# The first stage of a two-stage kernel written out pair by pair, with twelve input slots instead of eight

**Profiler page.** The page is one execution under the profiler, slowest core; times in us unless marked ns, Lnnn a source line. Parts: engine busy times, 40 slices in busy tenths (PEclk is TensorE's granted clock), DMA queues, the critical chain, the costliest instruction groups (busy, mean ns, idle before and its releaser), DMA issues.

```text
span 620.5 us, 17218 instructions
## 1 busy us (share of the span) xinstructions
PE 579.8 (93%) x5744; PEld 411.1 (66%) x5745; DVE 436.9 (70%) x745; ACT 402.6 (65%) x703; POOL 443.9 (72%) x550
## 2 busy tenths in 40 slices
PE   6987999999898988389999999999999999999996
PEld 4222333332432322189999999999999999999995
DVE  5575778877687877347777777777777777777774
ACT  4898999898676777145555566655555665555553
POOL 3828999999989000228888888888888888888880
PEclk9998999999999999879999999999999999999999
DMA  6796989998979997765787788887777887777743
GB/s 183 230 303 202 310 286 318 286 320 286 295 202 309 295 312 204 240 239 176 212 222 214 216 226 227 221 219 208 219 207 223 223 224 224 212 212 214 217 127 137
DMA packets 63387, 145.83 MB, mean 235 GB/s; under 512 B 9323, under 2 KB 30582, under 8 KB 63350
## 3 DMA queue, kind: packets, MB, share of 16 engines
q1 hardware_dynamic: 62806, 145.10, 78.2%
q10 hardware_dynamic: 544, 0.27, 0.2%
HBM read 75.93 MB, written 67.27 MB: 231 GB/s over the span
## 4 chain that ended last, share of the span: by engine, by line
PE 65%; DMA 17%; SPq 10%; issue 3%; DVE 2%; ACT 2%; ACTq 0%; DVEq 0%
PE psum L1207 20%; DMA x_scratch<-xt 12%; PE psum L1184 11%; PE psum L1216 10%; PE psum L1159 9%; PE psum L1113 5%; PE psum L1189 3%; SPq L318 3%; PE psum L1101 3%; SPq L333 3%; PE psum L1166 2%; DMA xt<-in_x_dram 2%; SPq L313 2%; DVE xt L920 1%; SPq L325 1%
## 5 line engine op out<-in xcount | busy, mean ns | idle before, releaser
L1207 PE MATMUL psum<-toep,xs 128*128 128x256 f16 (+1 forms) x1536 | 158.8, 246 | 0.0
L736 ACT ACTIVATE hid<-psum,bias_all 128x1024 f32<-128x1024 f32 x128 | 135.5, 1109 | 30.0 <-PE psum L1103 29.9
L788 ACT ACTIVATE state<-psum 128x128 f16<-128x128 f32 x192 | 53.3, 278 | 144.3 <-PE psum L1184 128.7
L1207 PEld LDWEIGHTS psum<-toep,xs 128*128 128x128 f16 x1536 | 131.9, 98 | 10.5
L1113 PE MATMUL psum<-hid,w_sb 128*64 128x512 f32 x512 | 125.3, 607 | 8.6 <-DVE xt L920 4.3
L920 DVE SCALAR_TENSOR_TENSOR xt<-psum,b_col,xt 128x1024 f32<-128x1024 f32 x64 | 82.1, 1283 | 64.1 <-PE psum L1113 64.0
L959 DVE SCALAR_TENSOR_TENSOR xs<-psum,xs 128x512 f16<-128x512 f32 x128 | 88.5, 691 | 53.7 <-ACT xs L777 53.7
L486 POOL TENSOR_TENSOR gen<-far_u,near_c 128x512 f32 (+2 forms) x66 | 69.2, 1048 | 61.7 <-issue 56.8
L1101 PE MATMUL psum<-xs,w_tab 64*128 64x512 f16 x384 | 97.0, 387 | 12.6 <-ACT hid L736 12.3
L1184 PE MATMUL psum<-xs,in_tab 128*128 128x128 f16 x1152 | 96.3, 220 | 1.0 <-DVE xs L959 0.7
L1103 PE MATMUL psum<-xs,w_second 64*128 64x512 f16 x384 | 97.0, 388 | 0.0
(11 more groups left out here) (155 smaller groups left out, 767.1 us busy)
## 6 DMA issues: line engine op xcount, KB each, us to landing
xt<-in_x_dram SPq DMA_DIRECT2D x64, 512.0 KB, 5.2
x_scratch<-xt SPq DMA_DIRECT2D x128, 256.0 KB, 4.0
out_dram<-xt SPq DMA_DIRECT2D x64, 512.0 KB, 3.0
xt<-x_scratch SPq DMA_DIRECT2D x62, 512.0 KB, 5.3
toep<-k_halves SPq DMA_DIRECT2D x64, 128.0 KB, 6.0
w_second<-w_tab SPq DMA_DIRECT2D x64, 32.0 KB, 4.8
xt<-x_scratch SPq DMA_DIRECT2D x2, 448.0 KB
ws_raw<-in_L_cond_W_sess_dram ACTq DMA_DIRECT2D x1, 256.0 KB, 4.0
```

The lines of the kernel that those rows point to most:

```text
L736: nc.scalar.activation(hid[:, s % 2, j, :], flat(hid_banks(s, j)), ACT.Gelu, bias=bias_all[:, bass.ds(2 * p + j, 1)], scale=UNSCALE).then_ ...
L1207: M(y[:, 0:CHUNK - b * P], u_halves[u][:, s % 2, PER * c + b, :], toep[:, s % NT, half, b * P:CHUNK], start=c % 2 == 0 and b == 0 and n == ...
```

**Starting point.**

- median of 3 runs: 624.38 us (623.34 to 625.44)
- the profiled execution: 622.38 us
- its span: 620.5 us
- mean granted clock: 0.986
- PE / DVE / ACT / POOL busy: 93% / 70% / 65% / 72%
- 16 DMA engines, mean rate: 235 GB/s

**Task.**

```python
# x: (128, 64, 1024) f32; itok_B_0_7 picks one of 8 sessions for each of the 128 rows
xm = x * cmask[:, :, None]
h = jnp.einsum('bct,bch->bht', xm, W_sess[session_ids]) + b_sess[session_ids][:, :, None]
h = jax.nn.gelu(h, approximate=False)
out = jnp.einsum('bht,hs->bst', h, W2) + b2[None, :, None]
x = x + out * tmask[:, None, :]
...
# second layer: causal convolution over t with one kernel K for each of the 64 channels
K = 2.0 * jnp.einsum('hn,hnl->hl', Ct, jnp.exp(dtA[:, :, None] * jnp.arange(length))).real
y = irfft(rfft(u, n=2 * L) * rfft(K, n=2 * L)[None])[..., :L] + u * D[:, None]
x = x + y * mask[:, None, :]
```

**Change tried.** The first stage is written out for all 64 pairs on every engine, so every slot, address and count of it but the weight offset is a constant. There are twelve input slots. The load of x for pair p + 10 waits for the store of pair p - 2. High halves are made two pairs ahead, as the low halves are; DVE, where it makes one, makes it just before the low half of the same pair. The addition is done in two halves of 512 columns, one for each PSUM bank; `output` counts each bank and waits for each bank's addition by itself. For the first two channels of the second stage the rows of the last four pairs are copied from the slots; for channels 0 to 2 the rows of the first 56 pairs are loaded from pair 58 on, for channels 3 and 4 behind pair 63, and for channels 2 to 4 the rest follows after the last store. The mask of the second stage is made after its first splits. The second stage's slots are the last eight of the twelve (`XO + s`).

```diff
...
     NX = 8
+    XS = 12
+    XO = XS - NX
...
-        xt = sb("xt", [P, NX, T], F32)
+        xt = sb("xt", [P, XS, T], F32)
...
+        def parts_of(h):
+
+            return 6 if h < EARLY else 2 if h < PARTED else 1
+
+        PARTED = 5
...
+        def by_dve(p):
+
+            return p >= SHARE_PAIR and p % 2 == 1
+
+        def act_halves(p):
+
+            return p + 1 if p < SHARE_PAIR else SHARE_PAIR + (p - SHARE_PAIR) // 2 + 1
+
+        def dve_halves(p):
+
+            return (p - SHARE_PAIR) // 2 + 1
+
+        def stored(p):
+
+            return x1_stored[p % XS], 32 * (p // XS + 1)
...
+            def load_x(p):
+                sp.dma_start(xt[:, p % XS, :], x[2 * p:2 * p + 2].rearrange("b c t -> (b c) t")).then_inc(x_loaded[p % XS], 16)
...
+            def store_x1(p):
 
                 for j in range(2):
-                    sp.dma_start(x1_dram[:, bass.ds(2 * p + j, 1), :].rearrange("c b t -> (c b) t"),
-                                 xt[j * H:(j + 1) * H, slot, :]).then_inc(x1_stored[slot], 16)
+                    sp.dma_start(x1_dram[:, 2 * p + j:2 * p + j + 1, :].rearrange("c b t -> (c b) t"),
+                                 xt[j * H:(j + 1) * H, p % XS, :]).then_inc(x1_stored[p % XS], 16)
...
+            def stage1():
+                for p in range(PAIRS):
+                    if p % NX == 1 and p + NX - 1 < PAIRS:
+                        at = offsets(p + NX - 1, NX)
+                    if p == K_PAIR + 2:
+                        turn_kernel()
+                    sp.wait_ge(x1_ready, 2 * p + 2)
+                    if p >= PAIRS - 2:
                         for h in range(EARLY):
-                            copy_rows(h, PAIRS - 1, s)
-                    store_x1(p, s)
-                    if not (last and s > 0):
-                        nxt = (s + NX - 1) % NX
-                        if not (first and s == 0):
-                            sp.wait_ge(x1_stored[nxt], 32 * (i + (1 if s > 0 else 0)))
-                            load_x(p + NX - 1, nxt)
-                            load_w(nxt, at[s])
-                    if last and 0 < s <= NT:
-                        load_toeplitz(s - 1, s - 1)
-                    if last and 3 <= s < 3 + EARLY:
-                        sp.wait_ge(x1_stored[s - 3], 32 * STEPS)
-                        load_rows(s - 3, 0, 2 * (PAIRS - NX))
-                    if last and s == NX - 2:
-                        for n in range(EARLY, s):
-                            sp.wait_ge(x1_stored[n], 32 * STEPS)
+                            copy_rows(h, p)
+                    store_x1(p)
+                    q = p + XS - 2
+                    if p >= 2 and q < PAIRS:
+                        sp.wait_ge(*stored(q - XS))
+                        load_x(q)
+                    if p >= 1 and p + NX - 1 < PAIRS:
+                        load_w(p + NX - 1, at[(p - 1) % NX])
+                    if p == SPLIT_PAIR + 2:
+                        store_kernel()
+                    if PAIRS - NX - NT <= p < PAIRS - NX:
+                        if p == PAIRS - NX - NT:
+                            sp.wait_ge(s_kstored, 64)
+                        load_toeplitz(p - (PAIRS - NX - NT), p - (PAIRS - NX - NT))
+                    if p == PAIRS - 6:
+                        for n in range(PAIRS - XS, PAIRS - NX):
+                            sp.wait_ge(*stored(n))
+                    if p >= PAIRS - 6 and p - (PAIRS - 6) < EARLY + 1:
+                        load_rows(p - (PAIRS - 6), 0, 2 * (PAIRS - NX))
+                    if p == PAIRS - 3:
+                        for n in (PAIRS - 4, PAIRS - 3):
+                            for h in range(EARLY):
+                                copy_rows(h, n)
+                    if p == PAIRS - 2:
+                        for n in range(PAIRS - NX, PAIRS - 4):
+                            sp.wait_ge(*stored(n))
                         for h in range(EARLY):
-                            load_rows(h, 2 * (PAIRS - NX), 2 * (PAIRS - 2))
-                            copy_rows(h, PAIRS - 2, s)
+                            load_rows(h, 2 * (PAIRS - NX), 2 * (PAIRS - 4))
+                    if p == PAIRS - 1:
+                        for h in range(EARLY + 1, PARTED):
+                            load_rows(h, 0, 2 * (PAIRS - NX))
...
-            for s in range(3, NX):
-                load_x(s, s)
-                load_w(s, at[s])
+            for p in range(3, NX):
+                load_x(p)
+                load_w(p, at[p])
             sp.dma_start(len_i[:], conv_lens.rearrange("(b a) -> b a", a=1)).then_inc(s_lens, 16)
-            stage1_step(0, True, False)
-            with sp.Fori(1, K_STEP) as i:
-                stage1_step(i, False, False)
-            stage1_step(K_STEP, False, False, midway=turn_kernel)
-            for i in range(K_STEP + 1, SPLIT_STEP + 1):
-                stage1_step(i, False, False)
-            store_kernel()
-            for i in range(SPLIT_STEP + 1, STEPS - 1):
-                stage1_step(i, False, False)
-            sp.wait_ge(s_kstored, 64)
-            stage1_step(STEPS - 1, False, True)
-
+            for p in range(NX, XS):
+                load_x(p)
+            stage1()
...
-            for s in range(NX):
-                sp.wait_ge(x1_stored[s], 32 * STEPS)
-            for s in range(EARLY, NX):
-                if s == NX - 2:
-                    for h in range(EARLY):
-                        sp.wait_ge(c_loaded[h], 64)
-                load_channel(s, s)
+            for p in range(PAIRS - 4, PAIRS):
+                sp.wait_ge(*stored(p))
+            for h in range(EARLY, PARTED):
+                load_rows(h, 2 * (PAIRS - NX), 2 * PAIRS)
+            for h in range(PARTED, NX):
+                load_channel(h, h)
...
-            def step(i, first, last, with_kernel=False):
-                for s in range(NX):
-                    p = i * NX + s
+            def stage1(begin, end):
+                for p in range(begin, end):
                     act.wait_ge(h_ready, p + 1)
-                    if not (first and s < 2):
-                        act.wait_ge(o_ready, p - 1)
+                    if p >= 2:
+                        act.wait_ge(o_ready, 2 * p - 2)
                     for j in (1, 0):
                         act.sem_inc(act_passed, 1)
-                        nc.scalar.activation(hid[:, s % 2, j, :], flat(hid_banks(s, j)), ACT.Gelu,
-                                             bias=bias_all[:, bass.ds(2 * p + j, 1)],
+                        nc.scalar.activation(hid[:, p % 2, j, :], flat(hid_banks(p, j)), ACT.Gelu,
+                                             bias=bias_all[:, 2 * p + j:2 * p + j + 1],
                                              scale=UNSCALE).then_inc(gelu_done, 1)
-                        if with_kernel and s == 0 and j == 1:
+                        if p == K_PAIR and j == 1:
                             evacuate_kernel()
-                    over, slot = divmod(s + AHEAD + 1, NX)
-                    if not (last and over) and not by_dve(i + over, slot):
-                        split_hi(i + over, slot, first and not over)
+                    if p + AHEAD < PAIRS and not by_dve(p + AHEAD):
+                        split_hi(p + AHEAD)
...
-            for s in range(AHEAD + 1):
-                split_hi(0, s, True)
+            for p in range(AHEAD):
+                split_hi(p)
             act.wait_ge(s_bias, 1)
-            step(0, True, False)
-            for i in range(1, TRIG_STEP):
-                step(i, False, False)
+            stage1(0, TRIG_PAIR)
...
-            def add_mlp(i, s, masked):
-                p = i * NX + s
-                dve.wait_ge(o_ready, p + 1)
+            def add_mlp(p, masked):
+                s = p % XS
                 if not masked:
-                    V.scalar_tensor_tensor(out=xt[:, s, :], in0=flat(mlp_banks), scalar=b2_col[:, 0:1],
-                                           in1=xt[:, s, :], op0=ALU.add, op1=ALU.add).then_inc(x1_ready, 1)
+                    for half in range(2):
+                        cols = slice(half * HALF, (half + 1) * HALF)
+                        dve.wait_ge(o_ready, 2 * p + half + 1)
+                        V.scalar_tensor_tensor(out=xt[:, s, cols], in0=mlp_banks[:, half, :], scalar=b2_col[:, 0:1],
+                                               in1=xt[:, s, cols], op0=ALU.add, op1=ALU.add).then_inc(x1_ready, 1)
...
-            def step(i, last, masked):
-                for s in range(NX):
-                    over, slot = divmod(s + AHEAD, NX)
-                    if not (last and over):
-                        split_lo(i + over, slot)
-                    over, slot = divmod(s + AHEAD + 1, NX)
-                    if not (last and over) and by_dve(i + over, slot):
-                        split_hi(i + over, slot)
-                    add_mlp(i, s, masked)
+                V.tensor_tensor(xt[:, s, :], xt[:, s, :], tmp[:], ALU.add).then_inc(x1_ready, 2)
 
```

(104 more changed lines are left out.)

85 lines of the change are left out of this document (33 added, 52 removed).

**After the run.** The kernel now needs 2.7% less time.

| | before | changed |
|---|---|---|
| median | 623.86 us (620.03 to 625.44, 4 runs) | 606.29 us (603.88 to 607.42, 4 runs) |
| the profiled execution, and its span | 622.38, 620.5 | 607.42, 605.6 |
| mean granted clock | 0.986 | 0.986 |

The ratio is 0.9734, with an interval from 0.9693 to 0.9774: 17.6 us less by the medians, 14.9 us between the two profiled spans. The forecast was 612 us, with a range of 604 to 620.

What follows compares the result with a forecast made beforehand. The prediction took PE to bound most of the first stage, at 3.4 us a pair, with further loss to late inputs and the seam. 624.4 - 5.5 (late inputs) - 8 (seam) + 1.5 (loop, DVE) = 612.4 us; range 604 to 620.

Steps and rivals of the forecast that it cites:

- The first stage is bound by PE; one pair costs it 3.4 us: First stage: PE bounds most of its length, at 3.4 us a pair, read from the spacing of the gelus.
- Late inputs give back 5.5 us, by twelve slots and a load that waits for the store two back: First stage, second half: PE idles 6.7 us in three stretches behind stores, issues and loads; 5.5 us of it should go.
- The new seam gives 8 us: Between the stages: only an issue and a 1.75 us copy follow the last addition, which begins a bank earlier; 8 us gained.
- the 11.3: Between the stages: us from the last addition, over at 253.2 us, to the second stage's first matmul at 264.5 us.
- the 6.7 us taken for a wait: Between the stages: the part of the 11.3 us counted as a wait for a store, beside 1.75 us of row copy.
- the picture of the prediction: Between the stages: the last addition is followed by an issue and a copy of 1.75 us only.
- High halves two ahead and DVE's own load cost 1.5 us: First stage: a closed loop of high halves, and DVE's own work from pair 40 on, lose 1.5 us.
- The loop that the prediction added up to 6.7 us for two pairs: First stage: gelu 2.1, high half 1.15, low half 1.5, hidden layer 1.5, waits 0.4 us, against PE's 6.8.

**Why the prediction was right in its direction and wrong in two of its steps.**

The forecast was 612 us, 12 us less than before; the change gave 606.29 us, 17.6 us less by the medians, inside the range of 604 to 620. It was inside because a term that was left out (a ring of waits, worth 9.5 us between the traces) and a term that was far too large (the passage to the second stage, 8 us in the forecast and 1.9 us between the traces) mostly cancelled. That was luck.

Some words first. The beat is the time from the start of one pair's output matmuls to the start of the next pair's; undisturbed it was 3.41 us before and is 3.27 us in the changed kernel. Other long beats are those above it, apart from the ones that hold the tables and the kernel products. The seam is the time from the last output matmuls of the first stage to the first transpose of the second. The lead of a load of x is the time from its issue to the high half made from it, as a median over the pairs 20 to 61.

**The main cause of the gain** is two bounds of the first stage that lay close together and that the change lifts both. One is a ring over the only two PSUM banks of the output layer: output matmuls 1.94 us, addition 1.28 us, two hand-overs (0.04 and 0.15 us), 3.41 us a pair. The addition by banks opens it, and the beat falls to 3.27 us, PE's own work. The other is the supply of x. The lead was 5.7 us before, where a load took 5.2 us to land, and ACT waited 13.3 us for loads; in the changed kernel the lead is 19.7 us and ACT never waits for one. The addition by banks put alone into the kernel before gave 621.42 us beside 622.69 (ratio 0.9986, 0.9956 to 1.0015): the beat was 3.27 us, but the other long beats lost 13.9 us in place of 8.7 and the seam took 13.9 us in place of 11.2. In the changed kernel the two parts were undone singly and together. With the addition in one piece again it took 614.14 us, with the old rule for loads (seven pairs ahead, behind the store of the pair before) 613.61 us, with both undone 618.4 us, against 606.29 us. As ratios to the kernel before these are 0.9891, 0.9856, 0.992 and 0.9734: what is left with both undone gives about 5 us, the two parts put onto that give about 2 us (loads) and 4 us (banks) singly and 11.6 us together. The 2 us are within the intervals of the runs.

**"The first stage is bound by PE; one pair costs it 3.4 us": wrong, and the largest miss.** The 3.4 us were read off the spacing of the gelus, with PE near 98% busy from 60 to 150 us, and taken for work. But the gap between the last hidden matmul and the output matmuls (start to start) was 0.45 us before and is 0.30 us in the changed kernel. The missing 0.15 us a pair was the wait for the addition, too thin to show in PE's busy share. One row on the page of the kernel before did show a part of it; in it L1113 is the output matmuls and L920 the addition, and the last numbers are the idle time of PE in front of them:

```profile
L1113 PE MATMUL psum<-hid,w_sb 128*64 128x512 f32 x512 | 125.3, 607 | 8.6 <-DVE xt L920 4.3
```

The ring was worth 8.6 us over 63 beats and 0.9 us at the last, between the traces. The last beat, which holds no hidden layer, was 3.41 us before and is 2.40 us in the changed kernel: before, the ring alone set it. The page "Perfetto Trace Analysis" of the Trainium skill, section "Matmuls", says that independent matmul groups should rotate through PSUM banks so that reading out one overlaps the next group's matmuls; the trace agrees: with bank-wise hand-over the addition overlaps the output matmuls, 3.27 against 3.41 us. Its section "Optimization Strategy" says that a gap that repeats on the engine that should be full can mean too little buffer space; this one repeated 3.4 us apart.

**"Late inputs give back 5.5 us, by twelve slots and a load that waits for the store two back": the waits did go, and had to; the rule for loads is only a part of why.** Together with the loss put at 1.5 us (below) the net forecast was 5.5 - 1.5 = 4.0 us; between the traces the other long beats lost 8.7 us before and 5.1 us after, 3.6 us. But with the addition in one piece and the old rule for loads both back, ACT waited for no load of x, the lead was 11.0 us and these beats lost 3.7 us, so at the long beat the waits were gone without the new rule. About 3.8 us of that lead come from the high halves, which are made two pairs ahead and no longer three: with three ahead again in the changed kernel the lead was 15.9 us in place of 19.7. The prediction booked these high halves as a loss alone. At the short beat the rule counts: with the old one the lead was 8.6 us, ACT waited 3.9 us for loads, and the kernel took 613.61 against 606.29 us. Not all of these 7 us are late loads, as in the profiled execution the granted clock was at 0.5 for 3.4 us at three places where it stayed at 1.0 in the changed kernel, which made three groups of output matmuls 4.6 us longer.

**"The new seam gives 8 us": wrong.** Three errors. First, the addition taken for the last, over at 253.2 us, was that of pair 62. The last ran later, as these lines of the timeline of the kernel before show:

```profile
251.89 1.28 DVE L920 SCALAR_TENSOR_TENSOR xt<-psum,b_col,xt 128x1024 f32<-128x1024 f32 x1 [2.12 <-PE psum L1113]
255.30 1.28 DVE L920 SCALAR_TENSOR_TENSOR xt<-psum,b_col,xt 128x1024 f32<-128x1024 f32 x1 [2.12 <-PE psum L1113]
```

The chain of waits had left the last pair aside because SP was still held by a store, and so it hid that 3.4 us of the 11.3 lay under work that stays. Second, the 6.7 us taken for a wait are the way of a store from its issue to its landing; SP stood waiting for 3.7 us of them. Third, that wait was replaced by issues. SP and PE in the changed kernel (L327 stores, L413 row copies, L409 loads of rows, L1142 the first transposes):

```profile
240.84 3.80 SPq L413 DMA_DIRECT2D xt<-xt  x6
244.69 1.14 SPq L327 DMA_DIRECT2D x_scratch<-xt  x2
246.00 1.46 SPq L409 DMA_DIRECT2D xt<-x_scratch  x2
247.51 1.10 SPq L413 DMA_DIRECT2D xt<-xt  x2
...
249.57 1.75 PE L1142 MATMUL psum<-ident,xt 128*128 128x128 f32 x7 [6.11 <-DMA xt<-xt]
```

The last addition was over at 242.96 us (241.35 + 1.61), but SP had six row copies, two stores and two loads to issue first and got to the copies of the last pair at 247.5 us. The seam fell from 11.2 to 9.3 us. With the old way of filling put back into the changed kernel it was 8.7 us and the time 604.65 us (ratio to before 0.9732, with the new seam 0.9734). There SP waited 1.8 us for stores of the last pairs in place of 3.7; the last load of x is issued ten pairs before the end and no longer seven, which may be why, but no run shows it. In the changed kernel the new recipe itself gave nothing. At a longer beat it is worth something: with the addition in one piece, so with one pair every 3.48 us, SP was in time, the first transpose came 2.6 us after the last addition (8.0 us before) and the seam took 5.9 us. There the picture of the prediction, an issue and a copy behind the last addition, held. With the old rule for loads besides, the transpose came 4.7 us after the addition and the seam took 8.0 us. In the changed kernel, at the shorter beat, SP was late.

**"High halves two ahead and DVE's own load cost 1.5 us": about right, and not resolved in the times.** The loop that the prediction added up to 6.7 us for two pairs was held against 6.8 us of PE, where PE needs 2 x 3.27 = 6.54 us, so it closes a little. With the high halves three ahead again the scattered beats of 3.35 to 3.5 us vanished (the other long beats lost 2.8 us, down from 5.1), but the time was 606.21 us, the same. DVE held its beat: from 202 to 233 us it was busy for 27.69 of 31 us and PE for all 31.

**What stays open.** With both main parts undone the written-out kernel was still 4.9 us faster than the kernel before (ratio 0.992, 0.9892 to 0.9948), although its beat of 3.48 us costs it 4.3 us more. Between the traces the other long beats lost 5.0 us less and the seam 3.2 us less. Two parts can stand behind the smaller loss in long beats, and no run separates them at the old rule for loads: the written-out form, with SP's addresses as constants, and the high halves two ahead. The lead rose from 5.7 to 11.0 us; by the 3.8 us above most of it is the high halves. The DMA rate from 60 to 150 us does not decide it either: it was 300 GB/s in the loops, 311 written out with the old rule and 313 in the changed kernel, and both parts differ between the first two. Also open is why the ring closes at 3.48 us written out and at 3.41 us in loops: the addition began 0.10 us after the output matmuls ended and not 0.04 us.

**What to carry to other kernels.**

An engine that is 98% busy can still be paced by a ring through a buffer that it shares with its reader: add up write, hand-over, read and hand-over, and compare with the spacing of the groups before calling the spacing work. A group that has no other work before it, such as the last one, shows the ring bare. Where two bounds lie within some per cent of each other, try the cures together, as each alone may show nothing. Compare the time from a load's issue to its first use with the time that it takes to land: making the use later lengthens it as well as issuing the load sooner does. Before pricing the end of a stage from the chain of waits, find the last instruction of the stage in the timeline, and count the issue time of every DMA that takes the place of a wait.

**What the runs showed of the hardware.**

A DVE instruction of one shape took very different times while POOL worked. In the kernel with the old rule for loads a low half took 3.78 us, where the median was 1.35 us up to 198 us, while POOL worked, and where it was 1.28 us once POOL had stopped; POOL was in a row of tensor-tensor operations on SBUF. In the changed kernel a high half of DVE took 2.47 us there, against 0.74 us once POOL had stopped (L898 is this high half, L907 the low half, L1088 the hidden layer):

```profile
186.31 2.47 DVE L898 TENSOR_SCALAR xs<-xt,channel_scale 128x1024 f16<-128x1024 f32 x1
...
187.60 0.63 POOL L493 TENSOR_TENSOR gen_t<-far_v,near_s 128x256 f32<-128x256 f32 x1
...
190.64 0.38 PE L1088 MATMUL psum<-xs,w_tab 64*128 64x512 f16 x1 [1.99 <-DVE xs L907]
```

It cost one beat of 5.3 us. The page "SBUF — State Buffer" of the Trainium skill, section "Who interferes with whom", says that a DVE instruction with two SBUF inputs contends with a POOL instruction that reads SBUF, and one in a two-port mode with POOL at large; one with at most one SBUF input and outside these modes does not. The low half reads two tensors in SBUF, and the durations agree. So do those of the addition, which reads one tensor in PSUM and one in SBUF: it took 1.27 to 1.29 us in all 64 pairs of the kernel before, beside POOL or not. The high half reads one tensor in SBUF; whether it ran in a two-port mode no run shows. No run here took POOL's work away to show the cause.

Loads and stores together reached 326 GB/s over 16 us (186 to 202 us, DMA share 0.96) in the changed kernel. The prediction had read the same stretch of the kernel before, at 309 GB/s and a DMA share of 0.97, as one where the DMA engines are all but full.

PE's granted clock was at 1.0 over most of the first stage and fell to 0.5 in every one of these kernels at the tables and at the seam, each time while PE stood idle or within 1 us behind it: for 3.4 to 6.8 us at the tables, where PE had nothing to do for 4.6 to 5.1 us, and for 6.8 to 13.7 us at the seam.
